# Nearest neighbours added by GpSimd, set-up matmuls ahead of the tiles, gate bias copied by ScalarE, border distances between evictions, border additions on VectorE

### Which function is being tuned?

```python
h = relu(conv3x3(x, w3, b3))                  # x: 8 x 64 x 64 x 16, float32
theta = pi * sigmoid(conv1x1(h, w1, b1))
def _oriented_pool(x, vx, vy):                # 9 bilinear samples along a direction
    for t in range(-4, 5):
        acc = acc + _bilinear_sample(x, yy + t * vy, xx + t * vx)
    return acc / 9
tan_feat = _oriented_pool(x, cos(theta), sin(theta))
nor_feat = _oriented_pool(x, -sin(theta), cos(theta))
r = relu(conv1x1(concat(tan_feat, nor_feat), wr, br))
w = sigmoid(conv1x1(r, we, be))
x = (w[:16] + w[16:]) * x
...
# then: layer norm, 1x1, 2-D FFT, 1x1 (w_fc), gelu, inverse FFT, 1x1, residual,
# layer norm, 1x1, depthwise 3x3, gelu, 1x1, residual
```

### Which lines change?

The sum of the neighbours at distance 1 goes from VectorE to GpSimd, ahead of its other sums; the difference at distance 1 stays on VectorE, behind `tab`. The second and third tile change places, and the banks are dealt anew. The two groups of three `keep_clock` matmuls in the projection go; the one behind it grows from 3 to 4. Three set-up matmuls (`setup_ps`) and ScalarE's three evictions of them go from the folds to before the tiles; the four `ends_ps` matmuls go from before the tiles to behind the second tile's tangent half. The four matmuls that put the gate bias into PSUM become two ScalarE copies. `late` is loaded ahead of the zeros, without the table `half_of` and with `be` narrowed from 512 to 16 columns. Four of the nine `side_h` distances are made between evictions 8 and 11. The additions `side_r` and `ends` go from GpSimd to VectorE behind its last product.

```diff
+TILES[1], TILES[2] = TILES[2], TILES[1]
+TURNED_BANKS = [7, 4, 0, 5, 6, 7, 0, 5, 6, 7, 0, 5, 6, 7, 5, 1, 2, 6, 7]
+SIDE_FROM = 8
-KEEP_START, KEEP_PROJ, KEEP_TURN, KEEP_NEAR, KEEP_PART, KEEP_NORM = 10, 3, 3, 1, ...
+KEEP_START, KEEP_TURN, KEEP_NEAR, KEEP_PART, KEEP_NORM = 10, 4, 1, ...
...
+    late["be"] = np.repeat(np.stack([be[:, h].reshape(-1) for h in range(2)]), 64, 0)
...
 SyncE
             sp.dma_start(turn_sb[:, :], turn_in)...
+            sp.dma_start(late_sb[:, :], late_in).then_inc(S("late_loaded"), 16)
             (zeros to border_dram)
-            sp.dma_start(late_sb[:, :], late_in).then_inc(S("late_loaded"), 16)
...
 GpSimd
             pl.wait_ge(S("proj_sb"), 1)
+            pl.tensor_tensor(near_sum[:, 0, :], shifted(1), shifted(-1), ALU.add).then_inc(S("next_added"), 1)
             neighbours(2)
...
-            step(pl.tensor_tensor(side_r..., side_m..., side_m..., ALU.add))
-            (three halvings of side_r, one addition, two into ends)
+            ins.then_inc(S("side_m_made"), 1)
...
 ScalarE
-            copy(pad_sum, shifted(-1)[:, (W - 1) * KR:])
             act.activation(line, turn[:, :, :], ACT.Abs).then_inc(S("line_made"), 1)
+            act.wait_ge(S("late_loaded"), 16); act.wait_ge(S("setup_ps"), 1)
+            (hb1, mix, hb2 evicted from setup_ps)
...
             for s in range(1, KEPT):
                 keep(s)
+                if s == SIDE_FROM:
+                    act.wait_ge(S("side_t_made"), 1)
+                if s >= SIDE_FROM:
+                    side_far(s - SIDE_FROM - T, s - SIDE_FROM - T + 1)
+            side_far(KEPT - SIDE_FROM - T, T + 1)
...
+            for h, last in enumerate((17, 15)):
+                act.wait_ge(S("prod_made"), 2 + PRODUCTS.index(last))
+                copy(gate_ps[h]..., K("be")...to_broadcast([P, W // 2, 2 * CH])).then_inc(S("gate_bias"), 1)
...
 VectorE
-            v.scalar_tensor_tensor(out=near_sum[:, 0, inner], ...ALU.add).then_inc(S("near_made"), 1)
...
             v.tensor_tensor(tab[:, :, :, :], ...).then_inc(S("tab_made"), 1)
+            v.scalar_tensor_tensor(out=near_diff[:, 0, inner], ...ALU.subtract).then_inc(S("near_made"), 1)
             v.wait_ge(S("ends_ps"), 1)
             v.tensor_scalar(side_v...)
-            v.scalar_tensor_tensor(out=near_diff[:, 0, inner], ...)
...
             (last product)
+            v.wait_ge(S("side_m_made"), 1)
+            (side_r and ends as on GpSimd before)
...
 TensorE
-            keep_clock(KEEP_PROJ, bank[7])
-            projected(PROJ_FIRST, NW // 2)
-            keep_clock(KEEP_PROJ, bank[7])
-            projected(NW // 2, NW).then_inc(S("proj_ps"), 1)
+            projected(PROJ_FIRST, NW).then_inc(S("proj_ps"), 1)
             keep_clock(KEEP_TURN, bank[7])
+            pe.wait_ge(S("late_loaded"), 16); pe.wait_ge(S("tanh_sb"), 1)
+            (three matmuls into setup_ps)
-            (four matmuls into ends_ps)
...
             for s, (a, b) in enumerate(TILES):
+                if s == 2:
+                    border_ends()
...
-            folded(10)
+            folded(14)
             pe.wait_ge(S("prod_made"), 2 + PRODUCTS.index(16))
-            (three matmuls into setup_ps)
-            for cols in (lower, upper):
-                for h, rows in enumerate((lower, upper)):
-                    mm(gate_ps[h][cols, :], K("half_of")[rows, cols], K("be")[rows, :], True, False)
-            folded(4)
             pe.wait_ge(S("hb1_sb"), 1)
+            mm(dc_ps, hb1[:, :], K("fc")[0:HID, :]).then_inc(S("dc_ps"), 1)
...
+            pe.wait_ge(S("gate_bias"), 2)
```

More of the change, by code:

```diff
@@ L48 @@
 TILES = [(a, b) for n in range(1, T + 1) for a, b in [(AXIS, n), (n, n)] + [q for m in range(1, n) for q in ((n, m), (m, n))] if (a, b) != (T, T)]
-TURNED_BANKS = [7, 4, 5, 6, 0, 7, 5, 6, 0, 7, 5, 6, 7, 5, 6, 1, 2, 7, 5]
+TILES[1], TILES[2] = TILES[2], TILES[1]
+TURNED_BANKS = [7, 4, 0, 5, 6, 7, 0, 5, 6, 7, 0, 5, 6, 7, 5, 1, 2, 6, 7]
 KEPT = 12
+SIDE_FROM = 8
 PRODUCTS = [0, 1, 2, 12, 3, 13, 4, 14, 5, 15, 6, 16, 7, 17, 8, 18, 9, 10, 11]
@@ L57 @@
 KEEP_Z = 5
-KEEP_START, KEEP_PROJ, KEEP_TURN, KEEP_NEAR, KEEP_PART, KEEP_NORM = 10, 3, 3, 1, (2, 1), ((8, 6, 8), (4, 2, 6))
+KEEP_START, KEEP_TURN, KEEP_NEAR, KEEP_PART, KEEP_NORM = 10, 4, 1, (2, 1), ((8, 6, 8), (4, 2, 6))
 CHANNEL_OF = [CH * h + 2 * q + c for q in range(4) for h in range(2) for c in range(2)]
@@ L128, in mask_constants @@
     t["px_mask"] = pxm
-    t["half_of"] = np.zeros((P, P))
-    for r in (0, 64):
-        t["half_of"][r:r + 2] = np.arange(2)[:, None] == p[None] // 64
     return t
@@ L178, in laid_out_weights @@
     be = f["be_0"].reshape(2, 2, CH)
-    late["be"] = np.zeros((P, W * CH), np.float32)
-    for r in (0, 64):
-        late["be"][r:r + 2] = np.stack([np.tile(be[:, h].reshape(-1), W // 2) for h in range(2)])
+    late["be"] = np.repeat(np.stack([be[:, h].reshape(-1) for h in range(2)]), 64, 0)
     gate = z(16, KR, 2, 16, 2, CH)
@@ L331, in oriented_mixer @@
         conv_ps, z_ps, ends_ps, proj_ps = bank[5][:, 0:4 * W], bank[5][:, 4 * W:5 * W], bank[5][:, 5 * W:5 * W + 2 * DEPTH], bank[6]
-        turned_ps, setup_ps = [bank[i] for i in TURNED_BANKS], bank[2]
+        turned_ps, setup_ps, dc_ps = [bank[i] for i in TURNED_BANKS], bank[5], bank[2][:, 0:2 * HID]
         blocks = lambda b, i, n: bank[b][:, W * i:W * (i + n)]
@@ L396, in _ @@
                 sp.dma_start(pads, zeros_in[d]).then_inc(S("pads_out"), 16)
-            sp.dma_start(late_sb[:, :], late_in).then_inc(S("late_loaded"), 16)
-            sp.dma_start(masks_sb[:, :], masks_in).then_inc(S("late_loaded"), 16)
+            sp.dma_start(masks_sb[:, :], masks_in).then_inc(S("masks_loaded"), 16)
             sp.dma_start(img[:, :, :].rearrange("p x c -> p (x c)"), img_in).then_inc(S("img_loaded"), 16)
@@ L496, in _ @@
                                        border[:, q, :].rearrange("p (j k) -> p j k", k=KR).unsqueeze(2).to_broadcast([P, ND, DEPTH, KR]), ALU.mult)
[L497 to L506, removed]
+            ins.then_inc(S("side_m_made"), 1)
             pl.wait_ge(S("side_done"), 3)
-            pl.wait_ge(S("late_loaded"), 32)
+            pl.wait_ge(S("late_loaded"), 16)
+            pl.wait_ge(S("masks_loaded"), 16)
             step(pl.tensor_tensor(feg[:, :], K("fe"), K("g2").to_broadcast([P, HID]), ALU.mult))
@@ L545, in _ @@
             copy(projp[:, T:T + W, :].rearrange("p x k -> p (x k)"), proj_ps[:, :], scale=1.0 / LENGTH).then_inc(S("proj_sb"), 1)
-            pad_sum, pad_diff = near_sum[:, 0, (W - 1) * KR:], near_diff[:, 0, (W - 1) * KR:]
+            pad_diff = near_diff[:, 0, (W - 1) * KR:]
             act.wait_ge(S("proj_sb"), 1)
-            copy(pad_sum, shifted(-1)[:, (W - 1) * KR:])
             copy(pad_diff, shifted(-1)[:, (W - 1) * KR:], scale=-1.0).then_inc(S("near_pads"), 1)
@@ L552, in _ @@
             act.activation(line, turn[:, :, :], ACT.Abs).then_inc(S("line_made"), 1)
+            act.wait_ge(S("late_loaded"), 16)
+            act.wait_ge(S("setup_ps"), 1)
+            act.activation(hb1[:, :], setup_ps[0:HID, 64:64 + P], ACT.Identity, bias=K("b_te")).then_inc(S("hb1_sb"), 1)
+            act.activation(mix[:, :], setup_ps[:, 0:2 * HID], ACT.Copy, scale=K("g1")).then_inc(S("mix_sb"), 1)
+            copy(hb2[:, :], setup_ps[:, 192:192 + HID]).then_inc(S("hb2_sb"), 1)
             def minus(j):
@@ L584, in _ @@
                 keep(s)
-            act.wait_ge(S("side_t_made"), 1)
-            side_far(-T, T + 1)
-            act.wait_ge(S("side_far"), 1)
+                if s == SIDE_FROM:
[3 more added lines that the diff above has]
+            side_far(KEPT - SIDE_FROM - T, T + 1)
+            act.wait_ge(S("side_far"), 1 + KEPT - SIDE_FROM)
             flat = side_h[:, :, :].rearrange("p j n -> p (j n)")
             act.activation(flat, flat, ACT.Relu, bias=1.0, scale=-1.0).then_inc(S("side_h_made"), 1)
[L591 to L595, removed]
+            for h, last in enumerate((17, 15)):
+                act.wait_ge(S("prod_made"), 2 + PRODUCTS.index(last))
+                copy(gate_ps[h][:, :].rearrange("p (x n) -> p x n", x=W // 2), K("be").unsqueeze(1).to_broadcast([P, W // 2, 2 * CH])).then_inc(S("gate_bias"), 1)
+            act.wait_ge(S("masks_loaded"), 16)
             act.wait_ge(S("dc_ps"), 1)
             act.wait_ge(S("dcrow_clear"), 1)
-            act.activation(dcrow[:, 0:2 * HID], setup_ps[:, 256:256 + 2 * HID], ACT.Copy, scale=K("dc_mask")[:, 0:1]).then_inc(S("dcrow_sb"), 1)
+            act.activation(dcrow[:, 0:2 * HID], dc_ps, ACT.Copy, scale=K("dc_mask")[:, 0:1]).then_inc(S("dcrow_sb"), 1)
             act.wait_ge(S("sums_ps"), 1)
@@ L683, in _ @@
             v.wait_ge(S("proj_sb"), 1)
-            v.scalar_tensor_tensor(out=near_sum[:, 0, inner], in0=proj_ps[:, KR:], scalar=1.0 / LENGTH, in1=shifted(-1)[:, inner], op0=ALU.mult, op1=ALU.add).then_inc(S("near_made"), 1)
             v.wait_ge(S("turn_made"), 1)
@@ L689, in _ @@
```

(55 more changed lines are left out.)

### What did one profiled run look like?

The page is one execution under the profiler, slowest core; times in us unless marked ns, Lnnn a source line. Parts: engine busy times, 40 slices in busy tenths (PEclk is TensorE's granted clock), DMA queues, the critical chain, the costliest instruction groups (busy, mean ns, idle before and its releaser), DMA issues.

```text
span 91.9 us, 2149 instructions; the slowest of 8 cores (91.1 to 91.9 us)
## 1 busy us (share of the span) xinstructions
PE 84.3 (92%) x900; PEld 56.3 (61%) x900; DVE 45.2 (49%) x114; ACT 36.6 (40%) x77; POOL 32.3 (35%) x58
## 2 busy tenths in 40 slices
PE   5998999999999999999999789968999999799950
PEld 5965893555335423434587678953899899756510
DVE  0000879799949999100014757552083764640320
ACT  4102045776779200201137445455713733532130
POOL 7400029979991789988820500000000000000000
PEclk9999999999999999999999999999999999999999
DMA  2979930050000000000000000000000000000022
GB/s 40 231 162 325 241 139 6 2 71 22 4 0 7 0 0 7 0 4 0 4 0 0 0 7 0 0 0 0 7 0 0 7 0 0 7 0 0 0 57 57
DMA packets 2286, 3.23 MB, mean 35 GB/s; under 512 B 1040, under 2 KB 1424, under 8 KB 2276
## 3 DMA queue, kind: packets, MB, share of 16 engines
q1 hardware_dynamic: 2132, 3.00, 13.4%
q10 hardware_dynamic: 144, 0.09, 0.4%
HBM read 2.81 MB, written 0.28 MB: 34 GB/s over the span
## 4 chain that ended last, share of the span: by engine, by line
PE 81%; DVE 10%; ACT 4%; issue 2%; ACTq 0%
PE bank L855 80%; DVE st L805 1%; DVE near_sum L684 1%; DVE x L786 1%; DVE st L789 1%; PE bank L1046 1%; DVE kept L815 1%; ACT projp L531 1%; ACT prod L531 1%; ACT prod L608 1%; DVE near_diff L692 1%; DVE tab L688 1%; ACT st L619 1%; ACT hid L539 1%; DVE st L811 1%
## 5 line engine op out<-in xcount | busy, mean ns | idle before, releaser
L855 PE MATMUL bank<-clock_zeros 128*128 128x128 f32 x124 | 19.5, 309 | 1.0 <-DVE clock_zeros L657 1.0
L855 PEld LDWEIGHTS bank<-clock_zeros 128*128 128x128 f32 x124 | 17.0, 214 | 2.5 <-issue 1.2
L855 PE MATMUL bank<-near_sum,turn_c 64*64 64x512 f32 x60 | 17.3, 593 | 0.2 <-DVE near_diff L692 0.2
L855 PE MATMUL bank<-near_diff,turn_c 64*64 64x512 f32 x60 | 17.4, 593 | 0.0
L855 PEld LDWEIGHTS bank<-near_sum,turn_c 64*64 64x64 f32 x60 | 6.5, 132 | 7.6 <-issue 4.7
L855 PE MATMUL bank<-prod,place_c 128*64 128x512 f32 x40 | 9.5, 602 | 0.0
L531 ACT ACTIVATE kept<-bank 128x512 f32<-128x512 f32 x12 | 7.2, 597 | 3.3 <-PE bank L855 3.3
L855 PE MATMUL bank<-projp,turn_c 64*64 64x512 f32 x16 | 8.2, 602 | 0.0
L855 PE MATMUL bank<-near_sum,place_c 64*64 64x512 f32 x16 | 8.1, 598 | 0.0
L772 DVE TENSOR_TENSOR prod<-kept,bank 128x512 f32<-128x512 f32 x12 | 7.8, 681 | 0.0
L531 ACT ACTIVATE prod<-bank 128x256 f32<-128x256 f32 (+1 forms) x10 | 4.3, 429 | 7.8 <-PE bank L855 6.9
(11 more groups left out here) (168 smaller groups left out, 135.7 us busy)
## 6 DMA issues: line engine op xcount, KB each, us to landing
late_w<-in_late SPq DMA_DIRECT2D x1, 968.0 KB, 6.2
spec_c<-in_spec SPq DMA_DIRECT2D x1, 416.0 KB, 8.4
win<-in_win SPq DMA_DIRECT2D x2, 198.0 KB, 3.4
turn_c<-in_turn SPq DMA_DIRECT2D x1, 256.0 KB, 5.8
img<-in_img SPq DMA_DIRECT2D x1, 256.0 KB, 7.9
out<-prod SPq DMA_DIRECT2D x2, 128.0 KB, 2.3
border<-border_scratch SPq DMA_DIRECT2D x2, 72.0 KB, 3.2
front_w<-in_front ACTq DMA_DIRECT2D x1, 89.0 KB, 3.3
```

Of the source, the lines that this page charges most:

```text
L855: mm = lambda o, l, rhs, start=True, stop=True: pe.matmul(o, l, rhs, start=start, stop=stop, skip_group_check=True)
```

### How long did it take before?

| what | us |
|---|---|
| time, median of 3 (lowest, highest) | 93.80 (93.79, 94.01) |
| profiled execution, own time | 93.7 |
| its span, slowest core (all cores) | 91.9 (91.1 to 91.9) |
| TensorE busy | 84.3 (92% of the span) |
| VectorE, ScalarE, GpSimd busy | 45.2, 36.6, 32.3 |
| first tile matmul starts | 14.09 |
| last `prod` of the tiles ends, VectorE | 37.18 |
| last write of `ends`, GpSimd, ends | 42.57 |
| granted TensorE clock, mean of the slowest core | 1.000 |

### What happened to the run time?

New time over old: 0.969, so faster.

The kernel after takes 90.94 us (90.86 to 90.97, 4 runs) against 93.80 us before: ratio 0.969, 95% interval 0.9676 to 0.9705, that is 2.86 us less. Its profiled execution took 90.93 us; the slowest core's span is 89.1 us at a granted clock of 1.000, where it was 91.9 us. Two executions, one of the kernel before (104.06 us) and one of an experiment (102.69 us), had the four cores of one die at a granted clock of 0.85 to 0.93 and are left out. The kernel before was timed beside every run: 93.80 us beside the kernel after, 93.64 to 93.88 us beside the experiments, so differences between the kernel after and an experiment are known to some 0.2 us.

A forecast was written before the change was run, and what follows sets the result against it. TensorE was taken to bound the kernel, without a gap from 15.39 us to the gate. Gate bias 1.0, set-up matmuls 1.0 and start 0.95 us sum to 3.0 us: 91.0 us expected, 90.3 to 92.3 in 8 of 10 cases.

The forecast's parts named there:

- Gate bias: Its matmuls, holding TensorE from 38.22 us for about 1.0 us, go to idle ScalarE: all of that won.
- Set-up matmuls: Their 1.0 us on TensorE goes to a place where it would otherwise run fillers or wait.
- Start of the tiles: TensorE's unbroken stretch begins near 14.1 instead of 15.39 us; less 0.35 us for the ends matmuls, 0.95 us won.
- small losses: At the second tile, or by an eviction held up behind a distance: may take some tenths of a us.
- the two terms: The gate bias and the set-up matmuls, each forecast to take 1.0 us off TensorE.
- Border sums ready in time: Before TensorE comes to them at 40.2 us: ready at 38.9 us, a slack of 1.3.
- GpSimd's work on the border weights (`side_w`): Distances made between evictions let it start 2 us before 30.51 us, so side_m is there by 35.8 us.
- VectorE's additions: After products ending near 36.3 us, VectorE needs an estimated 2.6 us where GpSimd took 4.7.
- Each group of fillers: In the projection, each delays the next matmuls by about 0.86 us; without both, projection in SBUF near 11.5, not 13.24.
- A way to a slower kernel: The prediction gave a slower kernel a chance of 0.07; the quoted part names no cause.

### Why was the prediction right, and where one term was off?

The kernel became 2.86 us faster (93.80 to 90.94 us) because TensorE, which bounds it up to the gate, lost 2 us of work among the folds (the matmuls that add the weighted tiles up) and could start the tiles earlier. The forecast was 91.0 us, from a sum of 3.0 us. Term by term:

- Gate bias, copied by ScalarE instead of put there by four matmuls, forecast 1.0 us. Right. With the four matmuls put back (their operands in a table loaded later) the kernel took 91.97 us, 1.03 more, and they held TensorE from 38.67 to 39.69 us.
- Set-up matmuls moved from the folds to before the tiles, forecast 1.0 us. Right, and slightly too low. Put back among the folds they made 91.97 us, also 1.03 more. Ahead of the tiles they fill time in which TensorE otherwise idles 0.88 us for GpSimd's sum, and the first fold comes equally soon with them and without.
- Start of the tiles, forecast 0.95 us net. That it hangs on the projection was right; the size was off, and a path was missing. The first tile started at 13.25 us, not at 12.8, behind the set-up matmuls and a filler; the second started at 14.16 us where 14.1 was forecast, but the first fold came only 0.58 us earlier (32.75 to 32.17). The four small matmuls that bring the direction terms to the border rows (the ends matmuls) had been charged their 0.35 us on TensorE alone. VectorE waits 0.95 us for them, the factors that it makes next for the tiles' weights (`hats`) come late, ScalarE waits 1.28 us for these and evicts the early tiles late, and the seventh tile, which needs the third tile's bank, starts at 19.31 us. Without the wait it would have started near 18.75 us, an estimate from the 0.86 us that a tile takes (four tiles from 15.24 to 18.67 us in the run named next). With only these four matmuls moved ahead of the second tile the kernel took 90.22 us, 0.72 less, the wait of VectorE was gone and the seventh tile started at 18.67 us. In the kernel after itself the profile names no wait at the seventh tile; where the set-up matmuls were put back among the folds it does, 0.17 or 0.18 us for ScalarE's eviction on every core. The forecast had allowed some tenths for small losses without naming this path. The change as it stands is not the best form of itself.
- The folds gave 2.19 us where the two terms make 2.05 (1.02 + 1.03). The other 0.14 us is the break after the tenth fold, which the forecast did not count. The same fourteen folds take 6.30 us in two pieces (32.75 to 37.19 and 39.24 to 41.10 us in the kernel before) and 6.16 in one (32.17 to 38.33 in the kernel after); with the set-up matmuls put back they take 6.31 again.
- Border sums ready in time, forecast at 38.9 us with a slack of 1.3. Measured 39.18 and 1.28 (to 40.46). GpSimd's work on the border weights (`side_w`) started 1.37 us earlier, not 2, and VectorE's additions, for which the forecast named no row, took 2.69 us where it put 2.6 (in the kernel before, one addition for `near_sum` took 0.68 us on VectorE, 504 columns, and 1.27 on GpSimd, 512 columns; at that ratio GpSimd's 4.7 us would be 2.5, an estimate). That this move was needed was shown too: with the additions back on GpSimd TensorE waited 0.63 us and the kernel took 91.61 us, 0.67 more. The distances made between evictions were not put back alone; 1.37 us later, the sums would come at about 40.5 us, with no slack left (an estimate from these rows).
- Each group of fillers was priced at 0.86 us, 1.7 us for both. Put back into the kernel after they cost 2.0 us (92.90 us): the 1.7 us of their own and 0.15 us because they split the projection; the rest was not traced. So their removal gave more than the forecast counted, while the hidden layer, which precedes the projection, came 0.22 us later in this trace (7.97 against 7.75 us). That the second tile came within 0.1 us of its forecast is luck in this respect: two misses cancelled.

A way to a slower kernel, for which the prediction gave 0.07, is a clock that falls once the fillers are gone. In the kernel after it did not fall: the granted clock was 1.00 on all eight cores from 8 to 25 us. But that was no matter of course. The kernel before, with the same two groups of fillers taken out and nothing else changed, took 96.44 us: TensorE paused 1.60 us for the direction terms and then, on the slowest core, ran the tiles at 0.50 until 20 us. So the fillers could not simply go from the kernel before. The change lets TensorE meet work (one more filler, the set-up matmuls, the first tile at 13.25 us) where it would have paused. Of these only the set-up matmuls were tested, and they are not indispensable: with them among the folds the pause was 0.88 us and the clock stayed at 1.00 on all cores. How much is too much was not settled. A pause of 1.15 us, for a larger load, was followed by 0.83 and 0.73 on one core, one of 0.7 us on another core was not, and these kernels also differ in the filler work ahead of the pause.

### What carries over to other kernels?

Where one engine runs without a gap, price a change by what leaves that stretch and by when the stretch starts, and check each other input against its new, earlier deadline; here that gave 3.0 us against 2.86 measured. When a small instruction moves to a later place, follow who waits for its result through every engine until it comes back as a free buffer: 0.35 us of matmuls behind the second tile instead of ahead of it cost 0.72 us. A group of like matmuls that is broken in two costs more than what is put between: 0.15 us here, in the folds and in the projection. Fillers that hold the clock (1.00 with them, 0.50 from 13.3 to 20 us without them on core 0 of the kernel before) are tied to the waits around them; before taking them out, see that the wait that they covered goes too, and that no load which lands later brings it back.

### What did the runs show of the hardware?

- The same addition of 128x720 elements took 0.91 us on VectorE (kernel after) and 1.71 us on GpSimd (kernel before), a factor of 1.9.
- With 312 KB more in it (720 to 1032 KB) a load landed 8.1 to 9.3 us after its issue instead of 6.8 to 8.6, over the eight cores. On the core where TensorE waited 1.15 us for it the clock fell, and the kernel took 93.10 us or more, where the same matmuls with 712 KB in the load cost 1.03 us.
